# Cross-attention with routed experts: the steps between the last exponential and the first expert rewritten, and sixteen matmuls of constants on TensorE

### What does this kernel compute?

```python
x = x + tanh(g_xattn[0]) * attention(layernorm(x), ctx)   # 8 heads of 8 channels, 256 positions
x = x + tanh(g_ffn[0]) * experts(layernorm(x))

# experts, on 1024 tokens of 256 numbers, 8 experts, hidden size 704:
scores = xt @ gate_w.T
top_w, top_idx = top_k(scores, 2)
combine = scatter(softmax(top_w), top_idx)                # [1024, 8]
for e in range(8):
    h = silu(xt @ w1[e].T) * (xt @ w3[e].T)
    y = y + combine[:, e:e + 1] * (h @ w2[e].T)
```

### Which lines change?

- The loop ends at step 31. What the steps 32 to 35 did is written out behind it, per engine.
- Unit 31's product with the values goes to its own place in PSUM and no longer waits until unit 30 has been turned and normalized. VectorE, no longer ScalarE, copies it out.
- ScalarE copies tile 6's turned rows out of PSUM; VectorE did. GpSimd's sums of picks (tiles 5 and 6) and its six steps that place tile 6 move to VectorE, where placing takes four.
- VectorE takes tile 7's statistics and normalization ahead of tile 6's choice of experts. The weights of tiles 4 to 7 are computed in one group behind it all, where tiles 4 and 5 were a group inside the loop. The codes are sent in the same number of DMAs as before.
- TensorE makes 14 matmuls of constants (128 x 128 weights, 256 columns, float32), into PSUM that nobody reads, ahead of the first expert's transposes, and 2 behind them.

```diff
@@ -193,11 +192,14 @@
 
         ps_turn = bank[0][:, L:2 * L]
         ps_lg = bank[1][:, L:L + 2 * E].rearrange("p (s e) -> p s e", s=2)
-        ps_turn_last = ps_st[:, 0, 0:L]
-        ps_lg_last = ps_st[:, 1, 0:E]
+        ps_o_last = ps_qk[:, 0, :]
+        ps_oT_last = ps_st[:, 0, 0:L]
+        ps_turn_six = ps_st[:, 1, 0:L]
+        ps_turn_last = ps_st[:, 2, L:2 * L]
+        ps_lg_last = ps_qk[:, 1, 0:E]
         ps_rank_five = ps_st[:, 2, 0:E]
         ps_rank_six = ps_st[:, 3, 0:E]
-        ps_rank_last = ps_qk[:, 0, 0:E]
+        ps_rank_last = bank[0][:, L:L + E]
...
@@ -244,7 +246,7 @@
 
 
 
-        WEIGHED = [(0, 17), (2, 25), (4, 33), (6, None)]
+        WEIGHED = [(0, 2, 17), (2, 4, 25), (4, 8, None)]
 
         def overflow(eng):
...
@@ -493,13 +495,10 @@
                     send_codes(1)
             place(NT - 3)
             send_rows(NT - 3)
-            choose(NT - 2)
-            place(NT - 2)
-            send_rows(NT - 2)
-            pool.wait_ge(S["pos_done"], 1)
-            send_rows(NT - 1)
+            for n in (1, 2):
+                pool.wait_ge(S["pos_done"], n)
+                send_rows(NT - 3 + n)
             send_codes(2)
-            send_codes(3)
 
...
@@ -613,25 +607,30 @@
             def move_logits(c):
 
                 t = (c - 11) // 4
-                if c % 4 == 3 and 0 <= t < NT - 1:
+                if c % 4 == 3 and 0 <= t < NT - 2:
                     act.wait_ge(S["lgp_done"], t + 1)
-                    new = 2 if 1 <= t < NT - 2 else 1
+                    new = 2 if t >= 1 else 1
                     nc.scalar.copy(lgr[:, t, 0:new, :], ps_lg[:, 0:new, :]).then_inc(S["lgr_done"], 1)
 
...
             unit_steps(act, step)
 
+            root(3, slice(NT - 2, NT - 1))
+            act.wait_ge(S["rank_done"], 1)
+            nc.scalar.copy(lgr[:, NT - 2, 1, :], ps_rank_five).then_inc(S["lgr_done"], 1)
+            act.wait_ge(S["rT_done"], 1)
+            nc.scalar.copy(xnT[:], ps_turn_six).then_inc(S["xnT_done"], 1)
             root(4, slice(NT - 1, NT))
-            act.wait_ge(S["rT_done"], 1)
+            act.wait_ge(S["lgp_done"], NT - 1)
+            nc.scalar.copy(lgr[:, NT - 2, 0, :], ps_lg[:, 0, :]).then_inc(S["lgr_done"], 1)
+            act.wait_ge(S["rT_done"], 2)
             nc.scalar.copy(xnT[:], ps_turn_last).then_inc(S["xnT_done"], 1)
-            act.wait_ge(S["rank_done"], 2)
-            nc.scalar.copy(lgr[:, NT - 1, 1, :], ps_rank_six).then_inc(S["lgr_done"], 1)
-            weights(3)
+            weights(2)
 
...
+            def add_picks(t):
+
+                dve.wait_ge(S["pick_done"], t + 1)
+                dve.wait_ge(S["picks_done"], t)
+                V.tensor_tensor(picks[:, t, :], pick[:, t % 4, 0, :], pick[:, t % 4, 1, :],
+                                ALU.add).then_inc(S["picks_done"], 1)
+
+            def place(t, ranked):
+
+                dve.wait_ge(S["rank_done"], t - NT + 4)
+                both = lgr[:, 0:2].rearrange("p a b e -> p (a b) e")[:, 0:2, :]
+                link(V.tensor_tensor(lgr[:, NT, 1, :], ranked, c_of("regions"), ALU.add))
+                link(V.tensor_tensor(both, pick[:, t % 4], lgr[:, NT, 1, :].unsqueeze(1).broadcast_to([P, TOPK, E]),
+                                     ALU.mult))
+                link(V.tensor_reduce(idxf[:, 0, :], both, AX, ALU.add))
+                V.tensor_copy(pos[:, t, :], idxf[:, 0, :]).then_inc(S["pos_done"], 1)
+
             def differ(n):
 
...
@@ -854,40 +867,65 @@
             def all_steps(p, c):
                 step(p, c)
                 routing(c)
-                if c == NU:
-                    V.tensor_scalar(std1[:, NT - 2:NT - 1], pair2[:, 1:2], EPS, None, ALU.add).then_inc(S["xn_eps"], 1)
-                if c == NU + 1:
-                    deviations(3, NT - 2, NT - 1)
-                    V.tensor_scalar(cx_sb[:, (NT - 2) * L:(NT - 1) * L], att[:], pair2[:, 0:1],
-                                    rstd1[:, NT - 2:NT - 1], ALU.subtract, ALU.mult).then_inc(S["xn2_done"], 1)
 
             unit_steps(dve, all_steps)
 
-            t = NT - 1
+            six, t = NT - 2, NT - 1
+            dve.wait_ge(S["x2_aggr"], six + 1)
+            V.tensor_scalar(std1[:, six:t], pair2[:, 1:2], EPS, None, ALU.add).then_inc(S["xn_eps"], 1)
+            top_two(NT - 3)
+            add_picks(NT - 3)
+
+            dve.wait_ge(S["pv_done"], NU)
+            dve.wait_ge(S["o_done"], NU - 1)
+            V.tensor_copy(o_sb[:, 1, :], ps_o_last).then_inc(S["o_done"], 1)
+
+            def normalize(v, turned):
+
+                o_v = turned.rearrange("p (k h d) -> p k h d", k=2, h=4)
+                dve.wait_ge(S["oT_done"], v + 1)
+                V.reciprocal(rec[:, v % 2, :, :], o_v[:, :, :, D]).then_inc(S["rec_done"], 1)
+                dve.wait_ge(S["rec_done"], v + 1)
+                half = on[:, (v // 4) % 2, :, (v % 4) * 32:(v % 4) * 32 + 32].rearrange("p k (h d) -> p k h d", d=D)
+                V.tensor_tensor(half, o_v[:, :, :, 0:D],
+                                rec[:, v % 2, :, :].unsqueeze(3).broadcast_to([P, 2, 4, D]),
+                                ALU.mult).then_inc(S["norm_done"], 1)
+
+            normalize(NU - 2, ps_o)
+            normalize(NU - 1, ps_oT_last)
+            deviations(3, six, t)
+            V.tensor_scalar(cx_sb[:, six * L:t * L], att[:], pair2[:, 0:1], rstd1[:, six:t],
+                            ALU.subtract, ALU.mult).then_inc(S["xn2_done"], 1)
+            dve.wait_ge(S["aT_done"], NT)
+            dve.wait_ge(S["x1_kept"], NT)
+            dve.wait_ge(S["xn2_done"], NT - 1)
+            V.tensor_scalar(att[:], ps_t, bv_sb, gt[:, 0:1], ALU.add, ALU.mult).then_inc(S["att_done"], 1)
+            dve.wait_ge(S["att_done"], NT)
+            V.tensor_tensor(x_sb[:, t * L:], x_sb[:, t * L:], att[:], ALU.add).then_inc(S["x1_done"], 1)
+            dve.wait_ge(S["x1_done"], NT)
+            V.bn_stats(st6[:, 0, :], x_sb[:, t * L:]).then_inc(S["x2_stat"], 1)
+            dve.wait_ge(S["x2_stat"], NT)
+            V.bn_aggr(mv2[:, t, :], st6[:, 0, :]).then_inc(S["x2_aggr"], 1)
             dve.wait_ge(S["x2_aggr"], NT)
             V.tensor_scalar(std1[:, t:], mv2[:, t:, 1], EPS, None, ALU.add).then_inc(S["xn_eps"], 1)
-            top_two(NT - 2)
             deviations(4, t, NT)
             V.tensor_scalar(cx_sb[:, t * L:], x_sb[:, t * L:], mv2[:, t, 0:1], rstd1[:, t:],
                             ALU.subtract, ALU.mult).then_inc(S["xn2_done"], 1)
+            top_two(six)
+            add_picks(six)
+            place(six, ps_rank_six)
             dve.wait_ge(S["lgp_done"], NT)
             link(V.tensor_copy(lgr[:, t, 0, :], ps_lg_last))
             V.max(top8[:, t, :], lgr[:, t, 0, :]).then_inc(S["top_done"], 1)
             dve.wait_ge(S["top_done"], NT)
             link(V.max_index(idx8[:, t % 2, :], top8[:, t, :], lgr[:, t, 0, :]))
-            differ(3)
-            link(V.tensor_tensor(pick[:, t % 3], c_of("iota_e").unsqueeze(1).broadcast_to([P, TOPK, E]),
-                                 idx8[:, t % 2, 0:TOPK].unsqueeze(2).broadcast_to([P, TOPK, E]), ALU.is_equal))
-            dve.wait_ge(S["picks_done"], NT - 1)
-            V.tensor_tensor(picks[:, t, :], pick[:, t % 3, 0, :], pick[:, t % 3, 1, :],
-                            ALU.add).then_inc(S["picks_done"], 1)
-            dve.wait_ge(S["rank_done"], 3)
-            link(V.tensor_tensor(lgr[:, NT, 1, :], ps_rank_last, c_of("regions"), ALU.add))
-            link(V.tensor_tensor(lgr[:, 0:2].rearrange("p a b e -> p (a b) e")[:, 0:2, :], pick[:, t % 3],
-                                 lgr[:, NT, 1, :].unsqueeze(1).broadcast_to([P, TOPK, E]), ALU.mult))
-            link(V.tensor_reduce(idxf[:, 0, :], lgr[:, 0:2].rearrange("p a b e -> p (a b) e")[:, 0:2, :], AX, ALU.add))
-            V.tensor_copy(pos[:, t, :], idxf[:, 0, :]).then_inc(S["pos_done"], 1)
-            weigh(3)
+            V.tensor_tensor(pick[:, t % 4], c_of("iota_e").unsqueeze(1).broadcast_to([P, TOPK, E]),
+                            idx8[:, t % 2, 0:TOPK].unsqueeze(2).broadcast_to([P, TOPK, E]),
+                            ALU.is_equal).then_inc(S["pick_done"], 1)
+            add_picks(t)
+            differ(2)
+            place(t, ps_rank_last)
+            weigh(2)
             V.memset(hid[0:P - FTAIL, 0, :], 0.0)
             dve.wait_ge(S["total_done"], 1)
...
@@ -1037,10 +1075,6 @@
                     scores_t(p, c, 0)
                 if is_unit(c):
                     scores_t(p, c, 1)
-                if c == NU + 1:
-                    pe.wait_ge(S["exp_done"], 2 * NU)
-                    ranks(NT - 3, ps_rank_five).then_inc(S["rank_done"], 1)
-
                 if turns:
...
@@ -1052,7 +1086,7 @@
 
                 if routed is not None:
                     bank_free(p, c)
-                    if 1 <= routed < NT - 2:
+                    if routed >= 1:
                         ranks(routed - 1, ps_lg[:, 1, :])
```

(113 more changed lines are left out.)

### What does the profiler show before the change?

The page is one execution under the profiler, slowest core; times in us unless marked ns, Lnnn a source line. Parts: engine busy times, 40 slices in busy tenths (PEclk is TensorE's granted clock), DMA queues, the critical chain, the costliest instruction groups (busy, mean ns, idle before and its releaser), DMA issues. The chain is left out here.

```text
span 363.6 us, 6793 instructions
## 1 busy us (share of the span) xinstructions
PE 313.7 (86%) x2428; PEld 250.2 (69%) x2428; DVE 201.5 (55%) x572; ACT 144.7 (40%) x272; POOL 106.5 (29%) x177
## 2 busy tenths in 40 slices
PE   3568999999999999999844079999999999999980
PEld 2357787887778787876623058888888887878760
DVE  3858888888888998888435113232323232323220
ACT  2417777766677577766553001011111111010200
POOL 6010000404025070654764740504041313223131
PEclk9769999999999999999985569999999999999995
DMA  6456757645454355321072310312131313120215
GB/s 211 156 186 206 229 157 231 176 126 162 150 162 145 131 171 162 108 55 35 31 259 75 87 29 23 53 35 32 35 33 34 33 36 33 39 30 5 29 20 137
DMA packets 26008, 36.78 MB, mean 101 GB/s; under 512 B 6880, under 2 KB 21216, under 8 KB 25952
## 3 DMA queue, kind: packets, MB, share of 16 engines
q1 hardware_dynamic: 22000, 31.80, 28.8%
q0 software_dynamic: 3968, 4.48, 7.6%
HBM read 24.18 MB, written 9.00 MB: 91 GB/s over the span
## 5 line engine op out<-in xcount | busy, mean ns | idle before, releaser
L720 DVE TENSOR_REDUCE mraw<-bank 128x2 f32<-128x512 f32 x128 | 84.0, 673 | 7.5 <-PE bank L957 7.0
L957 PE MATMUL bank<-kz,qs 128*128 128x256 f32 x256 | 59.9, 329 | 9.3 <-DMA kz<-ks 6.0
L515 POOL DMA_INDIRECT acc_dram<-work_a,cg x24 | 35.7, 1490 | 105.9 <-DVE work_a L924 71.2
L583 ACT ACTIVATE work_a<-ps_st 128x1024 f32<-128x1024 f32 x64 | 63.0, 1024 | 4.3 <-PE ps_st L966 4.3
L957 PEld LDWEIGHTS bank<-kz,qs 128*128 128x128 f32 x256 | 40.9, 194 | 18.6 <-issue 3.9
L1138 PE MATMUL ps_st<-work_a,w_sb 128*128 128x288 f32 x192 | 51.3, 411 | 0.0
L1138 PE MATMUL bank<-work_a,w_sb 128*128 128x288 f32 x160 | 43.9, 414 | 0.9 <-DVE work_a L901 0.9
L1138 PEld LDWEIGHTS ps_st<-work_a,w_sb 128*128 128x128 f32 x192 | 37.2, 194 | 10.5
L966 PE MATMUL ps_st<-q,kz 128*128 128x256 f32 x256 | 37.8, 290 | 0.0
L973 PE MATMUL ps_x<-work_a,work_b 128*32 128x256 f32 x512 | 37.0, 387 | 0.6 <-issue 0.6
L1138 PEld LDWEIGHTS bank<-work_a,w_sb 128*128 128x128 f32 x160 | 30.9, 194 | 9.3 <-DVE work_a L901 1.2
(11 more groups left out here) (146 smaller groups left out, 450.0 us busy)
## 6 DMA issues: line engine op xcount, KB each, us to landing
w_sb<-in_wts SPq DMA_DIRECT2D x28, 544.0 KB
kz<-ks SPq DMA_DIRECT2D x128, 32.0 KB, 2.1
xs_dram<-zero SPq DMA_DIRECT2D x8, 288.0 KB, 3.3
work_a<-xs_dram SPq DMA_DIRECT2D x8, 288.0 KB, 3.4
w_sb<-in_wts SPq DMA_DIRECT2D x1, 2176.0 KB, 10.0
acc_dram<-x_sb SPq DMA_DIRECT2D x8, 128.0 KB, 3.6
x_sb<-in_xin SPq DMA_DIRECT2D x1, 896.0 KB, 7.5
cx_sb<-in_ctx SPq DMA_DIRECT2D x1, 896.0 KB, 5.8
```

The source lines that it names most:

```text
L515: nc.gpsimd.indirect_dma_start(out=acc_dram, out_offset=bass.IndirectOffsetOnAxis(ap=cg[0:many, m, 0:1], axis=0), in_=ys[0:many, m, :], in ...
L583: nc.scalar.activation(es[:, c % 2, 2 * pair:2 * pair + 2, :, :].rearrange("p h k q -> p (h k q)"), ps_st[:, 2 * pair:2 * pair + 2, :].rea ...
L720: V.tensor_reduce(mraw[:, v % 2, h, :], turn_bank(v, h)[:].rearrange("p (k f) -> p k f", k=2), AX, ALU.max).then_inc(S["max_done"], 1)
L957: ins = mm(turn_bank(v, h)[:, qc * L:(qc + 1) * L], lhsT=qs[:, v % 4, qc * P:(qc + 1) * P], rhs=kz[:, v % 4, h, :], start=True, stop=True)
```

### What were the times without the change?

| | us |
|---|---|
| time, median of 3 (lowest to highest) | 366.69 (365.71 to 367.03) |
| profiled execution: its time | 365.36 |
| profiled execution: its span | 363.6 |
| TensorE matmul busy | 313.7 (86%) |
| VectorE busy | 201.5 (55%) |
| ScalarE busy | 144.7 (40%) |
| GpSimd busy | 106.5 (29%) |
| mean granted TensorE clock, share of full | 0.938 |

### Did it help?

New time over old: 0.9751, so faster.

The changed kernel takes 357.61 us (median of 4 runs, 356.99 to 357.70), beside 366.86 us (365.71 to 367.03) for the kernel before: a ratio of 0.9751, 95% interval 0.9728 to 0.9774, or 9.2 us less. The profiled execution took 357.53 us; its span is 355.6 us.

A forecast was written before the change was run, and what follows sets the result against it. Where the change acts, a serial chain, not a busy engine, was taken to bound the kernel. 6.4 us from the chain plus 2.3 from the clock make 8.7, giving 358.0 us, range 355.8 to 361.5.

The forecast's parts named there:

- The main cause: Last exponential to last row DMA: steps set in new order, last DMA at about 196.3 instead of 202.76, 6.4 us saved.
- A serial chain, not a busy engine: From the last exponential to the first expert, a serial chain bounds the kernel; reordering it saves 6.4 us.
- the way to slower: VectorE gives the tail's gain back, clock stays down, constants end behind the rows: about 369.5 us; chance of slower 0.02.
- list of what leaves the chain: Removed from the chain: unit 31's values waiting for unit 30, tile 6's work in between, GpSimd's placing.
- its last four row DMAs without a gap: At the routing's end GpSimd sends four row DMAs without a gap, the last at about 196.3 instead of 202.76.
- The clock: At the first expert, constants raise TensorE's clock from 0.50: 2.0 us, and about 0.4 on the transposes, counted as 2.3.
- The step that missed: Ahead of the first expert, the clock rises after some 4 us; constants end near 202, ahead of rows at about 203.6.
- A term left as it was: Behind the last row DMA, landing and the 4.82 us load stay as they are; rows there at about 203.6.
- the sum of 8.7: Whole saving: 6.4 us from the chain plus 2.3 from the clock, giving 358.0 us.
- The two constants behind the transposes: In the first expert, the two matmuls behind the transposes hide under VectorE's copy; 1 us added in the strongest slower case.
- the milder one: Milder form of the way to slower: tail gained, but the constants end at 206.4; about 363 us.

### Why was the prediction right?

The forecast was 358.0 us with a range of 355.8 to 361.5; 357.61 us were measured, beside 366.86 before.

**The main cause** is that the serial chain from the last exponential to the last row DMA became shorter. Counted from the end of the last exponential, that DMA goes out at 12.23 us instead of 18.90: 6.67 us less. With the rewritten steps alone, and no matmuls of constants, the kernel took 359.88 us, 6.6 us below the kernel before as measured beside it (366.45); the whole change saved 9.2. The forecast put this part at 6.4 us, by setting the same durations in their new order, and put the last DMA 12.4 us behind the last exponential.

**A serial chain, not a busy engine.** The forecast held that order and waits set the end here and no engine's load, and named the opposite, VectorE overloaded by the steps it takes on, as the way to slower. Over the 12.23 us VectorE is busy for 8.14 us, TensorE for 8.28 and GpSimd for 9.09 (8.44, 6.79 and 10.68 of the 18.90 before), so none is full. Two of the chain's pieces were put back one at a time. With unit 31's product waiting again for unit 30, the last DMA went out 1.37 us later and the kernel took 358.99 us. With the square root of tile 6 behind the copy of the ranks again, VectorE waited 1.38 us for it, the last DMA went out 1.45 us later, and the kernel took 358.45 us. Each delay arrived whole at the last DMA. The forecast's list of what leaves the chain did not name the table load. If the two add, which no run with both put back shows, 3.9 us of the 6.67 remain (tile 7 ahead of tile 6's choice, the small copies and sums elsewhere, GpSimd's earlier first pair of DMAs); these are read from the two timelines and were not taken apart by runs. The forecast had GpSimd send its last four row DMAs without a gap. They nearly do: between the second and the third stand 0.39 us instead of 0.30, as the third waits for tile 7's positions. So tile 7's positions alone could come earlier by only some 0.1 us before GpSimd's DMAs set the end; that is an estimate from this one trace.

**The clock.** The forecast gave 2.3 us to TensorE's clock. Before, it stood at 0.50 of full (the 1.2 GHz level) until 3.6 us into the first expert's up matmuls. After, the transposes and the first twelve up instructions ran at 1.00 (2.4 GHz); the transposes took 0.72 us instead of 1.21, and those up instructions 3.18 instead of 4.94. That is 2.25 us. The forecast had 0.4 and 2.0 us, which make 2.4 and not the 2.3 of its sum; the first four instructions took 1.24 us where it had counted 0.97. Without the constants the changed kernel took 2.3 us more (359.88). The Trainium skill, "TensorE: Matmul & The Clock Gate", section "HAM oscillation — how this bites in real kernels", tells of the same thing from the other side: a wait for a DMA between stretches of matmuls takes the clock down, and the next stretch starts slowly. The trace agrees: with seven matmuls of constants instead of fourteen, TensorE was idle for 4.2 us ahead of the rows, the clock was down again before they came, and the kernel took 359.80 us, about as much as with none.

**The step that missed.** The forecast let the clock rise after some 4 us and the fourteen matmuls end near 202 us, 1.6 us ahead of the rows. The clock rose after 5.2 us, and they ended at 203.94 us, 0.35 us ahead of the first transpose of the rows. It cost nothing here, and the margin was luck: the clock's rise came anywhere from 3.1 to 5.3 us behind the first constant in the kernels measured. The forecast took only an end behind the rows for a danger. An end too far ahead is one as well: with the same fourteen in the kernel before, TensorE stood idle for 2.2 us between them and the rows, the clock fell, and 365.16 us were measured, 1.3 us below the kernel before; eighteen, which ended 1.45 us ahead, kept the clock and gave 364.57 us, 2.4 us below the kernel before as measured beside it.

**A term left as it was.** The forecast kept the load of the first expert's rows at 4.82 us. It took 4.44, and the transposes followed 0.1 us sooner: 0.5 us that the sum of 8.7 did not have. The change does not touch this load. In the eight kernels profiled it took from 4.44 to 5.31 us, and no run shows what sets it.

**The two constants behind the transposes.** The forecast had them hide under VectorE's copy. They ended at 205.90 us and the copy at 205.86; the up matmuls began at 205.92. They hide, with nothing to spare, and only at full clock. At half clock, with seven constants ahead of the transposes, they held the up matmuls back by 0.9 us, and the same with fourteen in the kernel before. The forecast had 1 us for this in its strongest way to slower, and left it out of the milder one (about 363 us).

**Why the spans show 8.0 us and the medians 9.2.** The profiled execution of the kernel before was a quick one, 365.36 us beside a median of 366.86. Its last exponential ended 1.27 us earlier than in the changed kernel's profile. The attention code in that stretch has the same work, and from 40 to 182 us TensorE is busy for 138.4 and 138.2 us at 1.00; most of the difference, 0.84 us, is there at the exponential that starts at 41.81 us before and at 42.64 after, and stands at the start, where the granted clock from 10 to 20 us was 0.73 and 0.63, and from 20 to 40 us 0.88 and 0.84. In two other profiles whose attention code is that of the kernel before, those with fourteen and eighteen constants, the last exponential ended at 185.06 and 184.73 us, near the changed kernel's 185.13. From the exponential at 103.38 us (104.22 after) to the last it takes 79.5 to 79.6 us in the three profiled kernels with the code of before, and 79.5 to 79.9 in the five with the changed steps. So the difference says little or nothing of the change. Counted from that exponential, the first wide `down` matmuls come 9.4 us earlier: 6.7 from the chain, 2.2 from the clock and 0.5 from the load.

### What carries over to other kernels?

Where a tail of small dependent steps stands between two long stretches, add up the chain step by step and take out of it what only stands there by program order: a wait for a shared PSUM place, a table load that could come earlier, a step of another tile. Idle TensorE time ahead of a matmul stretch can be filled with matmuls of constants so that the stretch starts at full clock, but they must reach nearly to its start: check in the windows both that the clock has risen and that it is still up when the data land. Count from an event that both profiles share, as two executions can reach the same point over 1 us apart.

### What was not expected of the hardware?

- In these traces a full clock outlived only the shorter idle stretches. Idle for 0.35 us (changed kernel), 0.83 us (unit 31 waiting), 1.29 us (square root of tile 6 late) and 1.45 us (eighteen constants in the kernel before) left it at 1.00; idle for 2.2 us was followed by its fall just behind the first transposes, and in an idle stretch of 4.2 us it fell before the end.
- From the first matmul of constants to the rise it took from 3.1 us (eighteen in the kernel before) to 5.3 us (unit 31 waiting), with 5.2 in the changed kernel: for the same matmuls, no fixed time. With no constants, the clock rose 3.6 us behind the start of the up matmuls in one kernel and about 4.9 us in the other (first expert 16.12 and 16.78 us).
- The square root that follows a table load starts at once: in the changed kernel a load from 185.45 for 1.28 us, the square root at 186.74. Having the load on the chain cost 1.45 us in all. The Trainium skill, "ScalarE: Activation LUTs", section "What ACT_TABLE_LOAD costs", has about 1283 ns for the load and a further 1380 ns of drain for each switch, 2.66 us in all. The trace agrees on the load, 1.28 us, and differs on the rest: the copy ahead of the load ended at 185.43 us, 0.02 us before it, and the square root started 0.01 us behind it.
